# Cells of 2688 edges with a spill tile, single-window visits, and an announced loop branch in a graph network on one core

**Profile.** The page is one execution under the profiler, slowest core; times in us unless marked ns, Lnnn a source line. Parts: engine busy times, 40 slices in busy tenths (PEclk is TensorE's granted clock), DMA queues, the critical chain, the costliest instruction groups (busy, mean ns, idle before and its releaser), DMA issues. The chain is left out here.

```text
span 11673.7 us, 312850 instructions
## 1 busy us (share of the span) xinstructions
PE 6711.7 (57%) x115490; PEld 5241.7 (45%) x115491; DVE 6155.7 (53%) x19853; ACT 2917.5 (25%) x4088; POOL 3090.0 (26%) x3175
## 2 busy tenths in 40 slices
PE   1332333333444444444456665888878888688886
PEld 1222222222333333333345554666666666566665
DVE  3333333344333333333378887666656666666666
ACT  1111111111111111111100001555435554355553
POOL 5666666642444444444400000000000000000000
PEclk9555555556555555555578777999879999789988
DMA  2122122211222222222224553111101111011111
GB/s 71 48 49 48 46 49 49 48 31 49 60 59 58 60 58 58 60 58 60 59 81 150 149 150 106 51 51 51 44 27 51 52 49 48 24 46 51 51 49 43
DMA packets 326510, 700.75 MB, mean 60 GB/s; under 512 B 90944, under 2 KB 116160, under 8 KB 324534
## 3 DMA queue, kind: packets, MB, share of 16 engines
q1 hardware_dynamic: 198166, 563.55, 15.7%
q0 software_dynamic: 100352, 102.96, 4.5%
q10 hardware_dynamic: 26656, 16.06, 0.4%
HBM read 601.25 MB, written 81.02 MB: 58 GB/s over the span
## 5 line engine op out<-in xcount | busy, mean ns | idle before, releaser
L529 POOL DMA_INDIRECT arena<-table,arena x3136 | 3082.3, 983 | 2559.3 <-DVE arena L662 1596.6
L682 PE MATMUL ps_all<-arena 128*128 128x65 bf16 (+1 forms) x18816 | 1462.2, 231 | 2814.5 <-issue 2518.4
L1241 PE MATMUL ps_all<-arena 128*128 128x192 bf16 x22650 | 2407.5, 256 | 191.0 <-DVE arena L1141 157.2
L682 PEld LDWEIGHTS ps_all<-arena 128*128 128x128 bf16 x18816 | 1082.4, 121 | 3139.0 <-issue 3126.5
L1141 DVE TENSOR_SCALAR arena<-lanes,arena 128x256 bf16<-128x256 bf16 x11325 | 2260.7, 281 | 68.3 <-DVE arena L1137 2.9
L1241 PEld LDWEIGHTS ps_all<-arena 128*128 128x128 bf16 x22650 | 1895.6, 101 | 588.9 <-issue 571.7
L1111 ACT CAST arena<-ps_all 128x960 bf16<-128x960 f32 x1728 | 1657.1, 959 | 1880.7 <-PE ps_all L1231 1880.7
L610 DVE TENSOR_TENSOR agg<-ps_all,agg 128x130 f32 (+1 forms) x392 | 114.0, 291 | 3222.8 <-remote 1852.8
L1231 PE MATMUL ps_all<-wide,arena 128*32 128x192 bf16 x42336 | 1365.7, 257 | 498.8 <-issue 436.4
L1231 PEld LDWEIGHTS ps_all<-wide,arena 128*32 128x32 fp8e4 x42336 | 838.8, 99 | 879.1 <-issue 878.3
L402 POOL MEMSET wide<- 128x384 bf16 x4 | 1.7, 418 | 4393.3 <-POOLq L1314 3142.5
(11 more groups left out here) (202 smaller groups left out, 4699.3 us busy)
## 6 DMA issues: line engine op xcount, KB each, us to landing
arena<-cells_d SPq DMA_DIRECT2D x432, 412.5 KB, 3.4
arena<-lows_d SPq DMA_DIRECT2D x144, 800.0 KB, 5.2
arena<-in_dst_rows SPq DMA_DIRECT2D x196, 512.0 KB
cells_d<-arena SPq DMA_DIRECT2D x144, 412.5 KB, 5.6
arena<-in_edge_attr SPq DMA_DIRECT2D x196, 256.0 KB
arena<-table,arena POOLq DMA_INDIRECT x3136
wide<-attr_d SPq DMA_DIRECT2D x588, 48.0 KB
attr_d<-arena ACTq DMA_DIRECT2D x49, 192.0 KB
```

Of the source, the lines that this page charges most:

```text
L529: nc.gpsimd.indirect_dma_start(rows_f[:, g % SLOTS, j, :], None, table, bass.IndirectOffsetOnAxis(ap=src[:, g * TILES + j:g * TILES + j + ...
L682: last = nc.tensor.matmul(ps_pair[r % 2][:, b * width:(b + 1) * width], onehot[r % 2][b][:, j, :], value[r][:, j, i, 0:width], start=(b == ...
L1241: last = nc.tensor.matmul(ps_pair[k][:, b * PARTS * D:(b + 1) * PARTS * D], hot[k][:, q, b * P:(b + 1) * P], rows[:, q, :], start=(q == 0 ...
```

**Starting point.**

- runs: 11673.12, 11669.65, 11679.07 us
- the profiled execution: 11675.45 us, span 11673.7 us
- TensorE, VectorE, ScalarE, POOL busy: 57%, 53%, 25%, 26% of the span
- mean granted clock of TensorE: 0.717
- L1241, matmuls of the sums in the passes: 22650, 2407.5 us busy
- L1141, one-hot tiles: 11325, 2260.7 us busy
- L1231, gather matmuls: 42336, 1365.7 us busy
- loads of a cell's row, L1094: 432 of 412.5 KB, 3.4 us to landing

**Task.**

```
h = relu(layernorm(x));  x += L0(h)   # mean of h[src] + edge features, two batch-normed products
h = relu(layernorm(x));  x += L1(h)   # per edge relu([h[src], h[dst], attr] @ W1 + b1) @ W2, summed
h = relu(layernorm(x));  x += L2(h)   # twice: h @ W_self + segment_mean(h[src], dst) @ W_neigh + b
h = relu(layernorm(x));  x += L3(h)   # relu(dinv * segment_sum(dinv[src] * (h @ W)[src]) + b) + h
```

**Modification.** Cells have 21 tiles (2688 edges), so there are 75 instead of 144, and still 32 slots a page. Edges that find their page full go, up to 128 of a cell, to a 26th tile, the spill tile. Its rows are not gathered on TensorE: POOL fetches them with an indirect DMA, one per cell, from a bfloat16 copy of the three parts in memory (`table_b`). `x` gives its memory to these rows: `prepare_table` stores it before the first and third pass, and the passes 2 and 3 bring it back (`x_d`). Visits are exact: TensorE sums one window at a time (128 x 192), with half of a pair of one-hots, and only the windows that the cell's targets touch; a third and fourth window use a third buffer of one-hots, whose build stands ahead of the next cell's. There are two cells per iteration, the slots' targets stay in SBUF for all cells (`slot_dst`), and the loops of `over_rounds` announce their closing branch at the top. The slow path stands in a block of its own, entered where an edge finds no place in the spill tile either.

`cells_setup` has one rank buffer in PSUM instead of two, sums tiles by groups of five on TensorE (ScalarE evicts them), takes ranks by a maximum (the edge's own page is marked with 4096), and makes the spill slots in a new chain, `spill_slots`: nine operations on 21 to 672 columns, one after the other. TensorE has 361 matmuls per cell there instead of 130. The schedule is no longer sent through memory.

```diff
-CELL_TILES = 11
+CELL_TILES = 21
-CELL_STEP = 6
-CELLS = -(-EDGES // CELL_EDGES // CELL_STEP) * CELL_STEP
+CELL_STEP = 2
+CELLS = -(-EDGES // CELL_EDGES)
+SLOTS_OF = SLOT_TILES + 1
-PICK = 5
+PICK = 4
...
-                            nc.vector.tensor_tensor(ranked, ps_rank[r % 2][:, 0:CELL_TILES, 0:PAGES], cell_of[r],
-                                                    ALU.mult).then_inc(s_masked, 1)
...
-                            nc.vector.tensor_reduce(rank, ranked, AX.X, ALU.add).then_inc(s_rank, 1)
...
+                            nc.vector.tensor_reduce(
+                                top[:, 0:whole * BANK_TILES].rearrange("p (b t) -> p b t", b=whole),
+                                ps_rank[:, 0:whole, 0:BANK_TILES * PAGES].rearrange(
+                                    "p b (t w) -> p b t w", w=PAGES)[:, :, :, 0:WINDOWS], AX.X, ALU.max).then_inc(s_top, 1)
...
+                            nc.vector.tensor_scalar(over_cap[r % 2], top, MARK + CAP, None, ALU.is_ge).then_inc(s_over, 1)
+                            nc.vector.tensor_scalar(rank, top, MARK, None, ALU.subtract).then_inc(s_rank, 1)
...
+                        if within(it, r, 0, step):
+                            spill_slots(it, r)
...
+                            for b in range(4):
+                                for t in range(b * BANK_TILES, (b + 1) * BANK_TILES):
+                                    last = nc.tensor.matmul(
+                                        ps_sums[:, b * PAGES:(b + 1) * PAGES], same_b, cells[:, t, :],
+                                        start=(t == 0 and not within(it, r, 0, step)), stop=True, skip_group_check=True)
...
+                with nc.Fori(0, rounds, engines=[eng.engine], hint_back_edge=True) as it:
+                    of = schedule(eng, it, CELL_STEP + 1)
...
+            def segment(to, hot, half, rows, spill, tiles):
...
+                for q in tiles:
+                    last = nc.tensor.matmul(to, hot[:, q, half * P:(half + 1) * P],
+                                            rows[:, q, :] if q < SLOT_TILES else spill,
+                                            start=(q == 0), stop=True, skip_group_check=True)
+                return last
...
+                    for g in range(CELLS):
+                        nc.gpsimd.indirect_dma_start(
+                            spill[:, g, :], None, table_b,
+                            bass.IndirectOffsetOnAxis(ap=spill_row[:, g:g + 1], axis=0)).then_inc(s_fetched[g % 4][0], 16)
...
+                            with dve.If(low + 2 < end):
+                                build(2, g, low + 2, s_place_more, pairs + (low + 2), s_hot_more)
...
+                            build(k, g0 + (r + 1), low1, s_place, g0 * 2 + (2 * r + 4), s_hot)
...
                         hold(dve, s_sum, g0 + (r + 1))
+                        add_up(ps_first[r % 2], low, (more + low) + g, s_done)
+                        with dve.If(low + 1 < end):
+                            hold(dve, s_sum_more, more + (low + 1))
+                            add_up(ps_extra[0], low + 1, (more + low) + (g0 + (r + 1)), s_add_more)
                         with dve.If(low + 2 < end):
                             with dve.Fori(low + 2, end, 2) as w:
                                 hold(dve, s_sum_more, more + w)
+                                add_up(ps_extra[1], w, (more + w) + g, s_add_more)
...
-        prepare_table(norm="begun", parts_of=h, stored=None)
+        prepare_table(norm="begun", parts_of=h, stored="parts", keep=True)
...
+                    if bring:
+                        for b in range(2):
+                            w = slice(b * (WINDOWS // 2), (b + 1) * (WINDOWS // 2))
+                            sp.dma_start(x[:, w, :], x_d[:, w, :]).then_inc(s_back, 16)
```

More of the change, by code:

```diff
@@ new lines, in body @@
+                                if t + 1 < end:
+                                    nc.tensor.matmul(rank_tiles(t + 1, end), ones_b,
+                                                     cells[:, t:t + 1, 0:WINDOWS].to_broadcast([P, end - t - 1, WINDOWS]),
+                                                     start=False, stop=True, skip_group_check=True)
+                            hold(pe, s_summed, g0 + (r + 2))
+                            before = sums[(r + 1) % 2]
+                            for b in range(4):
+                                for lo in range((b + 1) * BANK_TILES, CELL_TILES, BANK_TILES):
+                                    end = min(lo + BANK_TILES, CELL_TILES)
+                                    last = nc.tensor.matmul(
+                                        rank_tiles(lo, end), ones_b,
+                                        before[:, b * PAGES:b * PAGES + WINDOWS].unsqueeze(1).to_broadcast(
+                                            [P, end - lo, WINDOWS]), start=False, stop=True, skip_group_check=True)
@@ L1008, in room @@
+            s_fetched = [again(f"s_fetched{k}", 16 * len(range(k, CELLS, 4))) for k in range(4)]
+            at = [SPILL_WORDS - WINDOWS * D]
             def room(n):
@@ L1037, in ranged, with schedule @@
+            def schedule(eng, it, n):
+                regs = [eng.alloc_register(f"cell_word_{nc.next_id()}") for _ in range(n * SCHED)]
+                eng.load(regs, sched[0:1, bass.ds(it * (CELL_STEP * SCHED), n * SCHED)])
+                return [ranged(eng, regs[k:k + SCHED]) for k in range(0, n * SCHED, SCHED)]
             def ranged(eng, regs):
+                most = CELLS * (WINDOWS + 1)
                 return (eng.snap(regs[0], donate=True, min_val=0, max_val=WINDOWS - 1),
-                        eng.snap(regs[1], donate=True, min_val=1, max_val=PAIR_END - 1),
@@ L1139, in build @@
                         hold(dve, placed, n_placed)
-                        for q in range(SLOT_TILES):
-                            last = nc.vector.tensor_scalar(hot[k][:, q, :], lanes[:, :], place[at][:, q:q + 1], None,
+                        for q in range(SLOTS_OF):
+                            last = nc.vector.tensor_scalar(pairs_hot[k][:, q, :], lanes[:, :], place[k][:, q:q + 1], None,
                                                            ALU.is_equal)
                         last.then_inc(signal, 2)
-                    def reduce_pair(k):
-                        return nc.vector.tensor_reduce(
-                            sums, ps_pair[k].rearrange("p (b i d) -> p b d i", b=2, i=PARTS), AX.X, ALU.add)
@@ L1284, in body @@
                         last.then_inc(s_sum, 1)
-                        low, end, more = of[r]
+                        low, end, more, pairs = of[r]
+                        every = range(SLOTS_OF)
+                        with pe.If(low + 1 < end):
+                            hold(pe, s_add_more, more + (low + 2))
+                            segment(ps_extra[0], pairs_hot[k], 1, picked[k], rows_of, every).then_inc(s_sum_more, 1)
                         with pe.If(low + 2 < end):
                             with pe.Fori(low + 2, end, 2) as w:
-                                hold(pe, s_hot_more, more + w)
-                                add(k, picked[r % 3], range(SLOT_TILES)).then_inc(s_sum_more, 2)
@@ L1296, in _ @@
+            past_pass()
+            s_back, back = again("s_x_back", 32 if bring else 0)
+            with nc.Block() as block:
+                @block.sync
+                def _(sp):
+                    if bring:
+                        for b in range(2):
+                            w = slice(b * (WINDOWS // 2), (b + 1) * (WINDOWS // 2))
+                            sp.dma_start(x[:, w, :], x_d[:, w, :]).then_inc(s_back, 16)
                 @block.gpsimd
```

658 lines of the change are left out of this document (390 added, 268 removed).

**Outcome.** New time over old: 0.9129, so faster.

| | before | after |
|---|---|---|
| median, us | 11671.4 | 10654.3 |
| its runs, us | 11655.3 to 11679.1 | 10632.0 to 10670.9 |
| profiled execution (its span), us | 11675.5 (11673.7) | 10670.9 (10669.2) |
| granted clock, mean | 0.717 | 0.674 |

The ratio is 0.9129, 95% interval 0.9109 to 0.9149. The forecast was 10350 in a range of 10140 to 10760: faster, as said, but with 1005 us gained in the profiled executions where the sum had 1322. The central term held. What is missing lies at the heads of the passes and in the build.

A forecast was written before the change was run, and what follows sets the result against it. TensorE was taken to end last in an ordinary cell of the passes, with stops at loop tops beside it. 11675.5 - 1260 (passes) - 92 (build) + 30 (around the passes) = 10354, told as 10350 us, range 10140 to 10760.

The forecast's parts named there:

- The central term: The three cell passes: 950 us each instead of 1370, VectorE the later engine, -1260 us in all.
- The loop top: Cell passes on VectorE: 37 tops instead of 23, 1.35 us each, 50 a pass, the branch's stop taken as gone.
- One sign of being wrong: Loop tops of the passes: idle time over 2 us in the profile after would point to rival (a).
- costs one instruction: Announcement of the closing branch in the pass loops: said to cost one instruction and take away about 3.5 us a stop.
- Rival (a): Loop tops of the passes: the branch stop stays, 390 us more, 10740, with clock loss up to 11200; chance 0.14.
- (c): Cell passes: TensorE's clock stays low from pauses in three-window cells, a pass takes 1280 us, total 11340; chance 0.04.
- (d): Cell passes on VectorE: branches of the exact visits are fetched, a pass grows by 1260 us, total 14100; chance 0.03.
- The build, -92: Build of the cells: 14.4 us per cell on VectorE, 1120 us in all instead of 1211.6, net -92 us.
- rival (b): Build of the cells: TensorE ends last, about 17.5 us per cell, 1370 us instead of 1120, total 10600; chance 0.12.
- it is hidden while the clock is mostly high: Build of the cells: TensorE's 11.2 us per cell at full clock is hidden, with the clock at 0.80 before.
- Around the passes, +30: Stores and returns of x, the table's stores, an extra block per pass and hidden spill fetches: together +30 us.
- the forecast's own range: Whole kernel: 10150 to 10540 us, from a pass of 900 to 1000 and a build of 1060 to 1170.

The follow-up runs named there:

- Experiments nine and ten: The paced kernel with 100, then 48 more, of TensorE's 361 matmuls per cell of the build left out: 10283.3 us (0.8813) and 10299.1 us (0.8827).
- the paced kernel: Changed kernel plus a register operation ahead of schedule waits, POOL sending spill fetch g only once cell g - 8 is gathered: 10456.9 us, ratio 0.8928.

**Why the prediction was right and where it failed.**

- **The passes, 950 each: right.** 934 in the mean, on VectorE's side as said: 80 us of waiting for TensorE in all three outside the heads. A visit repeats after 1.3 to 1.4 us where 1.27 was taken, the tiles of a build take 5.18 to 5.42 with 0.4 ahead.
- **The loop top: right in size.** The load of 12 words takes 0.855 (0.94 by the line between the earlier trace rows), the branch's stop is gone. One sign of being wrong did show: no idle time over 2 us at a top was to be seen, and there are 2.7 us (median) at each. But 1.2 of these stand before the next build of an ordinary cell as well, so a top adds 1.5 where the sum has 1.35; the sign was set too low. What took the stop away was chiefly the shorter loop. The announcement is worth 129 us in the pass whose loop lies badly and costs 29 in the others; "costs one instruction" missed that. Rival (a) fell, and so did (c), with a clock of 0.92 between 7540 and 8240, and (d).
- **The build, -92: the size failed.** -22 measured. VectorE's work per cell was 13.7 us where the sum had 14.4 (its maximum, 2.38 there, is 2.28 by the sum's own rule; measured 2.19 and 0.25 in two instructions). But TensorE ends last, the mechanism of rival (b): 1.8 us a cell. The step was "it is hidden while the clock is mostly high"; the clock was 0.75, and the fetches of a loop that no longer fits add pauses of 1.9 to 4.3 us that the estimate of 11.2 us had none of. Experiments nine and ten show that the lateness is TensorE's; how much of it is fetching and how much the 100 matmuls themselves, they don't part.
- **Around the passes, +30: the step that failed.** "The spill fetches ... issue in 0.95 us and a pause each and are due every 12: hidden." The issue took 0.944, as said, and the data was on time. But nothing made them come every 12: POOL sent all 75 at the head of the pass, and an unbroken stream of them holds the other engines up. Its price was 273 us of the 331 that came around the passes: 116.8 us from the first fetch to the first addition, where the paced kernel has 25.7, three times. The other 58 stand where the sum has 30. The measured terms without the stall give 11675 - 1314 - 22 + 58 = 10397.

The forecast's figure was therefore wrong by one mechanism (273), one size (70) and 28 of small terms, less 54 that the passes did better: 317 us between 10354 and 10671. That the range held is in part luck. The measured 10654 lies over the 10540 that ends the forecast's own range; the upper part was put in for the rivals (a) and (b), and what filled it was a stall that no rival names.

**What to carry to other kernels.**

A transfer that is due late must also be issued late: pace a long series of indirect DMAs by the work that uses them, a few ahead, rather than sending it at the head of a stage. Before a stage gets such a series, look at one that has it already: the trace of the kernel before showed the slowing in the edge passes. Ask of a loop not only how long it is but where it lies: the same body cost nothing in two places and 4 us an iteration in a third, which the count of instruction blocks in the DMA queues tells at once. Setting its head to a block's beginning gave more than announcing its branch. And when an engine's work per iteration doubles, look up whether its code still stays loaded.

**What the runs showed of the hardware that was not expected.**

- A stream of indirect DMAs issued every 1.25 us slows VectorE's tiles from 0.20 to 1.40 us apart and stops the exchange between TensorE and ScalarE for up to 43 us; plain DMAs of the same size every 0.78 us, with short rests, do not.
- Announced branches made a pass that fetches next to nothing 28 to 30 us longer (912.6, 908.3, 909.7 against 941.0, 937.1, 939.5), with the same additions and tiles.
- TensorE's loop of 1747 counted instructions was fetched anew in each iteration, 8.8 blocks of 16 KB.
- The edge passes, which neither kernel paces, are slowed by indirect DMAs too, on TensorE. POOL sends their indirect DMAs in groups of 8 (190 of 259), 16, 24 or 32, 1.25 us from start to start, and rests for 4.5 us or more between them. VectorE's tiles keep 0.20 us there, but TensorE's matmuls at L682, 0.05 us apart in the median behind the first two DMAs after a rest, come 1.40 us apart from the seventeenth on (452 of them). Here, in the kernel before, POOL's stream ends at 1101.1 and TensorE is free 3.5 us later:

```profile
1101.80 0.22 PE L682 MATMUL ps_all<-arena 128*128 128x65 bf16 x1 [1.90 <-issue]
...
1104.59 2.49 PE L682 MATMUL ps_all<-arena 128*128 128x65 bf16 x42 [0.47 <-issue]
```

```profile
1100.19 0.95 POOL L529 DMA_INDIRECT arena<-table,arena  x1 [0.30 <-issue]
1108.33 0.95 POOL L529 DMA_INDIRECT arena<-table,arena  x1 [7.20 <-DVE arena L662]
```

What that costs in the 5900 us before the cells, no run tells.
